# Layer 0's leaky step as a relu added by matmul, and fewer SyncE issues in layer 1, in a two-layer graph network

## What was changed

Layer 0: the leaky step of VectorE goes. ScalarE writes `over = relu(4 * A)` from PSUM, TensorE adds it to `A` by a matmul with the identity, so that `A` holds five times the leaky score, ScalarE copies that to `e` as before, and the exponential has a scale of 0.2. One-hots are made one item earlier (a ring of 8 in place of 4), the front matmuls run three items ahead in place of two, the gathers five in place of four. `we` and `over` lie in the tile `H`, which is free in that stage.

Layer 1: the two loads of the 32 edge attributes of a half become one load that writes both copies; the codes are issued by ScalarE, seven items ahead, under a semaphore of their own; the four holds among GpSimd's gathers go. In the aggregation VectorE reads an item's places ahead of the one-hots of a later item.

```diff
+                over_t = H[:, 0:8, :].rearrange("p n c -> p (n c)").rearrange("p (k e) -> p k e", k=2)
-                we_t = sb("l0_we", [P, 2, TJ, 2 * C], F32, st)
+                we_t = H[:, 8:24, :].rearrange("p n c -> p (n c)").rearrange("p (k j c) -> p k j c", k=2, j=TJ)
...
-                                    last = nc.tensor.matmul(A[b][:, mine_of], fd_t[:, s, h, k * C:(k + 1) * C], oht[:, g, mine_of],
-                                                            start=False, stop=(k == 2), skip_group_check=True)
+                                    last = nc.tensor.matmul(A[b][:, mine_of], fd_t[:, s, h, k * C:(k + 1) * C], oht[:, s, mine_of],
+                                                            start=False, stop=False, skip_group_check=True)
                             last.then_inc(a_ready, 1)
+                        def lift(lap, u, d):
...
+                            pe.wait_ge(over_ready, i + 1)
+                            nc.tensor.matmul(A[b][:, :], ident[:, :], over_t[:, b, :], start=False, stop=True,
+                                             skip_group_check=True).then_inc(lifted, 1)
...
                         def step(lap, u):
-                            front(lap, u, 2)
+                            lift(lap, u, 2)
+                            front(lap, u, 3)
                             turn(lap, u, 0)
                             collect(lap, u, -1)
...
-                            act.wait_ge(a_ready, i + 1)
+                            act.wait_ge(lifted, i + 1)
...
+                        def over(lap, u, d):
...
+                            act.wait_ge(a_ready, i + 1)
+                            if after(i, 2):
+                                act.wait_ge(lifted, i - 1)
+                            nc.scalar.activation(over_t[:, s % 2, :], A[s % 2][:, :], ACT.Relu,
+                                                 scale=1.0 / SLOPE - 1.0).then_inc(over_ready, 1)
...
-                            nc.scalar.activation(w_t[:, g, 0:IT + 1], w_t[:, g, 0:IT + 1], ACT.Exp).then_inc(w_ready, 1)
+                            nc.scalar.activation(w_t[:, g, 0:IT + 1], w_t[:, g, 0:IT + 1], ACT.Exp, scale=SLOPE).then_inc(w_ready, 1)
...
+                            over(lap, u, 3)
                             link(lap, u, 1)
-                            whose(lap, u, 4)
+                            whose(lap, u, 5)
...
-                        def leaky(lap, u, d):
-                            i, s, _ = item(lap, u, d)
-                            if not exists(i, NI):
-                                return
-                            e = e_t[:, s % 2, 1:IT + 1]
-                            dve.wait_ge(a_copied, i + 1)
-                            nc.vector.scalar_tensor_tensor(out=e, in0=e, scalar=SLOPE, in1=e,
-                                                           op0=ALU.mult, op1=ALU.max).then_inc(e_ready, 1)
...
-                            leaky(lap, u, 1)
...
-                            onehot(lap, u, 3)
+                            onehot(lap, u, 4)
...
-                            sp.dma_start(lo_t[:, s, :], code_d[bass.ds(i * IT, IT)].partition_broadcast(P)).then_inc(ld[s], 16)
...
-                                for t in (OF_H, OF_A):
-                                    sp.dma_start(in_t[t, s, there], ea32[:, bass.ds(offs[h], HT)]).then_inc(ld[s], 16)
+                                sp.dma_start(in_t[0:2 * EA, s, there],
+                                             ea32[:, bass.ds(offs[h], HT)].unsqueeze(0).to_broadcast([2, EA, HT])).then_inc(ld[s], 16)
...
-                                if j == 0 and after(i, 6):
-                                    hold(pool, pool_passed, (msg_ready, i - 5))
-                                if j == 1 and after(i, 2):
-                                    hold(pool, pool_passed, (h1s, i - 1))
-                                if j == 2 and after(i, 2):
-                                    hold(pool, pool_passed, (a1s, i - 1))
-                                if j == 3 and after(i, 3):
-                                    hold(pool, pool_passed, (h2s, i - 2))
...
+                        def codes(lap, u, d):
...
+                            if after(i, U):
+                                act.wait_ge(a1p, i - U + 1)
+                            act.dma_start(lo_t[:, s, :], code_d[bass.ds(i * IT, IT)].partition_broadcast(P)).then_inc(whose[s], 16)
...
+                            codes(lap, u, 7)
...
-                            dve.wait_ge(ld[s], 144 * (lp + 1))
+                            dve.wait_ge(whose[s], 16 * (lp + 1))
...
                         def step(lap, u):
+                            rows = places(lap, u, 0)
                             weigh(lap, u, 2)
-                            add(lap, u, 0)
+                            add(lap, u, 0, rows)
```

More of the change, by code:

```diff
@@ L122, in build @@
         pool_passed = sem("pool_passed")
+        s_got = sem("pr_got_here")
         def dram(name, shape, dt):
@@ L412, in prepare @@
                 s_back = sem("pr_back_here", st)
-                s_got = sem("pr_got_here", st)
                 s_near = sem("pr_near_ready", st)
@@ L421, in prepare @@
                 s_h = sem("pr_h", st)
-                done_with.extend([s_x, s_w, s_const, s_ends, s_chain, s_side, s_total, s_chunk, s_half, s_half_out, s_back, s_got,
+                done_with.extend([s_x, s_w, s_const, s_ends, s_chain, s_side, s_total, s_chunk, s_half, s_half_out, s_back,
                                   s_near, s_codes, s_codes_out, s_turned, s_took, s_var, s_root, s_h])
@@ L725, in layer0_edges @@
                 fd_t = sb("l0_fd", [P, U, HH, 3 * C], BF16, st)
-                oht = sb("l0_oht", [P, R, IT], BF16, st)
+                oht = sb("l0_oht", [P, U, IT], BF16, st)
+                over_t = H[:, 0:8, :].rearrange("p n c -> p (n c)").rearrange("p (k e) -> p k e", k=2)
                 qe_t = sb("l0_qe", [P, 2, 2, IT + 1], F32, st)
@@ L744, in layer0_edges @@
                 a_ready = sem("l0_a_ready", st)
+                over_ready = sem("l0_over_ready", st)
+                lifted = sem("l0_lifted", st)
                 a_copied = sem("l0_a_copied", st)
-                e_ready = sem("l0_e_ready", st)
                 q_ready = sem("l0_q_ready", st)
@@ L800, in step @@
                         def step(lap, u):
-                            gather(lap, u, 4)
+                            gather(lap, u, 5)
                         run_items(pool, step, PAIRS_OF_LAPS, 2 * U)
@@ L824, in front @@
                                 for k in range(3):
-                                    last = nc.tensor.matmul(A[b][:, mine_of], fd_t[:, s, h, k * C:(k + 1) * C], oht[:, g, mine_of],
-                                                            start=False, stop=(k == 2), skip_group_check=True)
+                                    last = nc.tensor.matmul(A[b][:, mine_of], fd_t[:, s, h, k * C:(k + 1) * C], oht[:, s, mine_of],
+                                                            start=False, stop=False, skip_group_check=True)
                             last.then_inc(a_ready, 1)
+                        def lift(lap, u, d):
+                            i, s, _ = item(lap, u, d)
+                            if not exists(i, NI):
+                                return
+                            b = s % 2
+                            pe.wait_ge(over_ready, i + 1)
+                            nc.tensor.matmul(A[b][:, :], ident[:, :], over_t[:, b, :], start=False, stop=True,
+                                             skip_group_check=True).then_inc(lifted, 1)
                         def turn(lap, u, d):
@@ L835, in turn @@
                             g, _ = ring(s, lp)
-                            ov = oht[:, g, :].rearrange("p (j e) -> p j e", j=TJ)
+                            ov = oht[:, s, :].rearrange("p (j e) -> p j e", j=TJ)
                             wv = w_t[:, g, 1:IT + 1].rearrange("p (j e) -> p j e", j=TJ)
@@ L931, in onehots @@
                                 act.wait_ge(acc_scaled, i - R + 1)
-                            nc.scalar.activation(rest_of[:, g:g + 1], oht[:, g, 0:1], ACT.Copy, scale=-1.0,
+                            nc.scalar.activation(rest_of[:, g:g + 1], oht[:, s, 0:1], ACT.Copy, scale=-1.0,
                                                  bias=1.0).then_inc(rest_ready, 1)
@@ L966, in onehot @@
                             dve.wait_ge(who_ready, i + 1)
[L967 to L971, removed]
-                                                    ALU.is_equal).then_inc(oht_ready, 1)
-                        def leaky(lap, u, d):
-                            i, s, _ = item(lap, u, d)
-                            if not exists(i, NI):
-                                return
-                            e = e_t[:, s % 2, 1:IT + 1]
-                            dve.wait_ge(a_copied, i + 1)
-                            nc.vector.scalar_tensor_tensor(out=e, in0=e, scalar=SLOPE, in1=e,
```

(22 more changed lines are left out.)

## The program it belongs to

```python
h = maximum(layernorm(x), 0)                       # layer 0
a = (h @ Ws.T + bs)[src] + (h @ Wd.T + bd)[dst]
e = where(a >= 0, a, 0.2 * a)                      # leaky step
ex = exp(e - segment_max(e, dst)[dst])
x = x + segment_sum(((h @ Wv.T + bv)[src]) * ex / segment_sum(ex, dst)[dst], dst)
h = maximum(layernorm(x), 0)                       # layer 1
scale = silu(silu(edge32 @ fc1 + b1) @ fc2 + b2) @ fc3 + b3
msg = silu((h @ W_node)[src] * scale + edge16 @ W_sh)
a = silu(concat(h[src, :64], h[dst, :64], edge32) @ aW1 + ab1)
alpha = mean(softmax(silu(a @ aW2 + ab2) @ aW3 + ab3, over all edges), heads)
x = x + layernorm(h + segment_sum(msg * alpha, dst) @ W_out)
```

## The kernel as it stood

| what | value |
|---|---|
| time, median of 3 runs | 4149.05 us (4139.13 to 4157.73) |
| profiled execution, its time | 4134.29 us |
| its span | 4131.9 us |
| mean granted TensorE clock, share of full speed | 0.878 |
| busy PE, DVE, ACT, POOL | 2962.6, 2432.7, 1878.0, 2058.3 us |
| inside layer 0's edge loop, 190 to 1740 us: PE, DVE, ACT, POOL busy | 999.58, 1291.47, 698.73, 1024.03 us |
| inside layer 1's edge loop, 1900 to 3480 us: the same | 1354.07, 547.53, 663.87, 801.35 us |

### Profiler output for the unedited kernel

How to read it: one execution, slowest core, us unless ns; L and a number is a source line. 1 busy time by engine, 2 the same in 40 slices (tenths; PEclk the granted TensorE clock), 3 DMA queues, 4 the chain that set the end, 5 groups by cost and what they waited for, 6 DMA issues and landing times. The chain is left out here.

```text
span 4131.9 us, 75862 instructions
## 1 busy us (share of the span) xinstructions
PE 2962.6 (72%) x17178; PEld 2160.9 (52%) x17178; DVE 2432.7 (59%) x4367; ACT 1878.0 (45%) x4170; POOL 2058.3 (50%) x1999
## 2 busy tenths in 40 slices
PE   4466666666666666448888888888888888856675
PEld 2355555555555555325555555555555555545564
DVE  7688888888888888843333333333333333366666
ACT  2344444444444444444444444444444444467775
POOL 3666667677666676125445455555545455500001
PEclk9688988898888898779899888888989898889997
DMA  4444444444444444035555555555555555635552
GB/s 139 148 128 125 129 127 130 126 132 135 127 124 128 126 131 126 22 118 170 164 165 168 165 164 169 170 163 168 167 162 169 166 168 162 178 119 152 150 151 75
DMA packets 455672, 589.40 MB, mean 143 GB/s; under 512 B 85539, under 2 KB 334717, under 8 KB 455486
## 3 DMA queue, kind: packets, MB, share of 16 engines
q1 hardware_dynamic: 332126, 281.55, 24.3%
q0 software_dynamic: 89664, 244.96, 20.2%
q10 hardware_dynamic: 33696, 61.23, 4.0%
HBM read 499.96 MB, written 87.43 MB: 142 GB/s over the span
## 5 line engine op out<-in xcount | busy, mean ns | idle before, releaser
L1200 POOL DMA_INDIRECT l_G<-rows_d,l_sidx x928 | 900.7, 971 | 875.7 <-ACT l_msg L1348 288.0
L796 POOL DMA_INDIRECT l_G<-rows_d,l_sidx x928 | 1052.7, 1134 | 444.4 <-issue 247.4
L1384 DVE TENSOR_SCALAR l_oht<-l_lo,mine 128x512 bf16<-128x512 bf16 x232 | 85.8, 370 | 1097.2 <-DMA l_in<-in_ea_dram 1029.2
L820 PE MATMUL l_A<-ident,l_G 128*128 128x128 f32 x928 | 173.9, 317 | 532.2 <-DVE l_oht L971 492.1
L1330 ACT ACTIVATE l_h<-l_H,l_cols 128x512 f32<-128x512 f32 x464 | 318.6, 687 | 375.8 <-issue 111.9
L868 PE MATMUL l_accp<-l_we,l_ohe 128*128 128x256 f32 x1856 | 471.4, 400 | 0.0
L820 PEld LDWEIGHTS l_A<-ident,l_G 128*128 128x128 f32 x928 | 113.0, 157 | 620.2 <-DVE l_oht L971 323.4
L1348 ACT ACTIVATE l_msg<-l_msg 128x512 f32<-128x512 f32 x232 | 146.0, 630 | 571.2 <-DVE l_msg L1410 453.6
L896 ACT ACTIVATE l_qe<-l_A 128x512 f32<-128x512 f32 x232 | 138.7, 598 | 579.0 <-remote 323.9
L868 PEld LDWEIGHTS l_accp<-l_we,l_ohe 128*128 128x128 f32 x1856 | 363.9, 207 | 44.8
L1557 PE MATMUL ag_accp<-ag_msg,ag_pick 128*128 128x128 f32 x1856 | 279.9, 299 | 149.4 <-DVE ag_pick L1599 114.1
(11 more groups left out here) (179 smaller groups left out, 5941.4 us busy)
## 6 DMA issues: line engine op xcount, KB each, us to landing
msg_d<-l_msg ACTq DMA_DIRECT2D x232, 256.0 KB
ag_msg<-msg_d SPq DMA_DIRECT2D x232, 256.0 KB, 2.6
l_fd<-dst_d SPq DMA_DIRECT2D x464, 96.0 KB
l_pd<-dst_d SPq DMA_DIRECT2D x464, 96.0 KB
l_lo<-mark_d SPq DMA_DIRECT2D x232, 128.0 KB
l_G<-rows_d,l_sidx POOLq DMA_INDIRECT x1856
l_lo<-code_d SPq DMA_DIRECT2D x232, 128.0 KB
l_in<-in_ea_dram SPq DMA_DIRECT2D x928, 32.0 KB
```

What stands on the lines that cost most here:

```text
L796: nc.gpsimd.indirect_dma_start(out=G[:, s, j, :], out_offset=None, in_=rows_d[0][:, :], in_offset=bass.IndirectOffsetOnAxis(ap=sidx[:, hal ...
L1200: nc.gpsimd.indirect_dma_start(out=G[:, s, j, :], out_offset=None, in_=rows_d[1][:, :], in_offset=bass.IndirectOffsetOnAxis(ap=sidx[:, hal ...
```

## On the chip

Change in run time: +1.9%.

The changed kernel takes 4221.66 us (median of 10 runs, 4210.97 to 4254.0), the kernel before 4148.68 us in the same comparison (10 runs, 4139.03 to 4159.42): a ratio of 1.019, 95% interval 1.0162 to 1.0217. The profiled execution spans 4192.2 us, 60.3 us more than before.

The account below looks back on a forecast made before the run. The prediction took SyncE's issues to pace layer 1 and VectorE's work to fill most of layer 0's item time, with GpSimd a floor. Its sum was 4149 - 170 - 140 - 5 = 3834 us, range 3725 to 4000.

Parts of the forecast that it names:

- 170 us off layer 1: Layer 1's edge loop: six SyncE issues instead of nine let TensorE pace; 170 us counted from an upper bound of 238.
- 140 off layer 0: Layer 0's edge loop: removing VectorE's leaky step takes about 0.6 of its 0.69 us off each of 232 items, 140 us.
- 5 off the aggregation: Aggregation: VectorE's reordered register loads were counted as a gain of 5 us.
- SyncE paced layer 1: Layer 1's edge loop: SyncE's nine issues an item set the pace, 7.69 us; six would need about 5.6 us.
- up to 238: Layer 1: upper bound of the gain from relieving SyncE, 1.03 us x 232 items = 238 us.
- unpaced gathers: Layer 1: gathers without holds, with ScalarE's added issue and engine hand-overs, give some back: 170 counted of 238 us.
- 6.66 us an item: Layer 1: TensorE's time per item without its wait, claimed to set the pace once SyncE is relieved.
- GpSimd's floor: Layer 0: GpSimd's gathers and the time between them set a least time of 5.5 us an item.
- the 6.07 us that I forecast: Layer 0: time per item after the change, from 6.67 us with about 0.6 us taken off.
- ScalarE's pauses: Layer 0: ScalarE's pauses of 272.8 us that no engine of the core ends were said to stay.
- The rival's number: 4219 us: unheld gathers crowd loads, layer 1 stays at 7.69 us, layer 0 gains 0.3 us an item; slower: chance 0.04.

## Review

### Why the prediction was wrong

It said 3834 us, in a range of 3725 to 4000; the change made the kernel slower, 4221.66 against 4148.68 us. The sum was 170 us off layer 1, 140 off layer 0 and 5 off the aggregation; the profiled executions gave 8.3 us more, 24.0 less and 70.6 more.

**The main cause of the loss is the aggregation's order, which I counted as a gain of 5 us.** VectorE's read of an item's two places (a 305 ns load and 190 ns and more of register arithmetic in its own queue) used to run while the 0.68 us one-hots of a later item did. The change moved it ahead of the one-hots, behind an addition of 0.29 us: 0.67 us of it show instead of 0.25, one-hots follow one another by 2.04 instead of 1.61 us, and the aggregation takes 468.4 instead of 397.8 us. This one move, put alone into the old kernel, costs 68.1 us; with it alone undone in the new kernel the aggregation takes 397.0 us again (both on another chip, where the moved read makes it 469 us). I priced it without looking at what the read had been hiding under, although VectorE's idle time of 0.54 us an item was in the profile. The Trainium skill, page "DMA: Bandwidth & Descriptors", section "Latency and other measured facts", gives a floor of about 600 ns for a `tensor_load`; here 202 of them, from a row in SBUF, have a median of 305 ns, and the measurement decides.

**SyncE paced layer 1: right in the mechanism, but its gain was spent by another part of the same change.** I had read that VectorE's and TensorE's waits for the loads come of SyncE's nine issues an item. With GpSimd's four holds put back and SyncE still relieved, the stage takes 1726.5 us, against 1843.0 us in the old form on the same chip: 116.5 us, where I had counted up to 238 and written down 170. Without the holds it takes 1839.9 us. So taking them out cost 113.4 us; I had entered "unpaced gathers" as part of a deduction of 68 us for all hand-overs together. That price of the holds' removal is the step that failed. Without them TensorE does the same work at a granted clock of 0.86 instead of 0.91, 6.59 instead of 6.24 us busy an item, and idles 1.27 instead of 1.17 us; why is open. That TensorE would then run at 6.66 us an item was too hopeful also with holds: 1400/189 = 7.41 us.

**Layer 0: the leaky step was not what bound the stage.** I took 0.6 us of its 0.69 us off each item, 140 us in all. In the same 1,300 us 196 items pass before and after, and the whole stage gains 24 us. Even that is not clear of the spread: on one chip the changed stage took 1494.5 us and the old one 1518.5, on another the changed one 1501.9 and 1545.3 and the old one 1543.5. The step that failed is that I made each item shorter by the work taken off VectorE: its busy time in the stage fell from 1264.8 to 1122.2 us, but its idle time rose from 254.2 to 371.8. GpSimd's floor, which I had put at 5.5 us an item (5.6 by the 816 gathers, 204 items, of those rows), is (917.7 + 221.3)/197 = 5.8 us after; that is not the whole answer, since it lies below the 6.07 us that I forecast and the 6.6 us that came. Where no pause falls VectorE's items follow one another by 4.81 us, faster than the gathers, and pauses of up to 17.8 us take the rest. With two of the four gathers left out, no long pause is left and the stage takes 1160.9 us against 1251.0 in the old form: the removal is worth 90 us there. So it is the gathers that stand against the gain. That the score's new way through ScalarE and TensorE makes the pauses by itself is ruled out, since that way is the same in the run without them. Four holds among the gathers did not help in this stage: 1,629 us, against 1,502 and 1,545 without them on the same chip.

**ScalarE's pauses, which I said would stay.** Their sum nearly did: ScalarE's waits that nothing recorded ends are 299.1 + 59.5 us before and 213.5 + 104.8 us after. But they came together; the longest went from 8.1 to 17.8 us.

**The rival's number came out by chance.** I had named 4219 us as the strongest way to the other side: layer 1 stays because unheld gathers crowd the loads, and layer 0 becomes 70 us slower. Layer 1 did stay, and through the gathers, but its loads were not late (the one-hot waits 0.0 us for them). The added 70 us lie in the aggregation, and not in layer 0.

What stays open is why the gathers make the others stand. The runs show that layer 0's pauses need them (none of these pauses with half of them), not what is held up.

### What to carry to other kernels

Before a register read is moved in an engine's queue, look at which instruction it ran under: behind one of 0.68 us most of it was hidden here, and the "earlier" place behind one of 0.29 us left 0.67 us of it open. Work taken off one engine is worth only what the others leave; here 0.69 us off each of VectorE's items brought 24 us with all gathers and 90 us with half of them. And a wait that looks idle is taken out in a step of its own, since its cost can cancel a true gain in the same stage and hide both, as 113.4 and 116.5 us did here.

### What the runs showed of the hardware

ScalarE can stand many microseconds behind a matmul that is, by its record, long over. The timeline of the kernel after, layer 0:

```profile
1083.54 0.96 PE L860 MATMUL l_W<-ident,l_w 128*128 128x128 f32 x4
...
1087.09 0.60 ACT L909 ACTIVATE l_qe<-l_A 128x512 f32<-128x512 f32 x1 [7.18 <-remote]
...
1097.72 0.95 POOL L798 DMA_INDIRECT l_G<-rows_d,l_sidx  x1 [0.30 <-issue]
1101.27 0.60 ACT L967 ACTIVATE H<-l_W 128x512 f32<-128x512 f32 x1 [13.59 <-remote]
```

By the program the copy at 1101.27 needs the transposes recorded from 1083.54 to 1084.50 and a sum that TensorE made before them; it starts 16.8 us after them, while GpSimd issues one gather after another until 1098.67. The records cannot tell whether the matmuls truly ended late or their semaphore came late. The Trainium skill, page "Perfetto Trace Analysis", section "Tensor Engine Instruction", says that a matmul's recorded end is an estimate and that the semaphore comes after it. The trace fits that, with 16.8 us between the recorded end and the copy, but no run here shows when the semaphore came. With half the gathers in layer 0 no wait of that stage ends with "remote", in the old kernel or the new one.

TensorE's granted clock, a mean over a stretch (1.00 is its higher level, 2.4 GHz, throughout), was lower in the two edge loops where ScalarE's waits of this kind were longer. In layer 1 it was 0.86 without the holds and 0.91 with them; in layer 0 it was 0.89 before and 0.90 after with all gathers, and 1.00 in both kernels with half of them. In the aggregation it was 0.86 with the read ahead of the one-hots and 0.99 with it behind them. The runs show what went together, not what sets the clock.
